# Fillers in two pauses, transforms ahead of a residual, an earlier read of the failed rows, mixes in three banks, bases between deltas

## The diff under test

TensorE gets small products whose results nobody reads (`keep_warm`): 12 ahead of the first product, 5 between the first transforms of phase 2 and the last tile of phase 1. The load of the residual of tile 14 goes behind the loads of transforms, context and FFN weights. In the last tiles of phase 1 the count of failed rows is made, and for the last tile read, sooner; VectorE's steps in tile 15 stand in another order, and the low half of the transforms goes from VectorE to GpSimd. ScalarE splits the first context and x1 ahead of a copy. In iteration 2 of phase 2 a transform goes ahead, with another bank, and the weights are split before the peaks are taken. In the tail the mixes use banks 6, 7, 5, 6 (before 6, 7, 6, 7), the last two spreads and the negated means go to GpSimd, bases are put between deltas, and VectorE writes the last tile, in place of ScalarE.

```diff
-PAIR_STEPS = 5
+PAIR_STEPS = 4
...
-        ps_w, ps_v = [ps[:, 1], ps[:, 6]], [ps[:, 2], ps[:, 1]]
+        ps_w, ps_v, ps_v_third = [ps[:, 1], ps[:, 6]], [ps[:, 2], ps[:, 1]], [ps[:, 2], ps[:, 7]]
...
-        ps_mix = [ps[:, 6 + j % 2, 0:BATCH * P // 2].rearrange("r (g a) -> r g a", g=BATCH) for j in range(NT // BATCH)]
+        ps_mix = [ps[:, (6, 7, 5, 6)[j], 0:BATCH * P // 2].rearrange("r (g a) -> r g a", g=BATCH) for j in range(NT // BATCH)]
...
+        def keep_warm(bank, stationary, moving, n):
+
+            for _ in range(n):
+                nc.tensor.matmul(bank[:, 0:P], lhsT=stationary, rhs=moving, start=True, stop=True)
...
             load_residual(NT - 3)
-            load_residual(NT - 2)
...
             load_context(2, 0)
+            load_residual(NT - 2)
             serve(0, 0)
...
                 turn_sparse(2)
+                if isinstance(n, int) and n == NT - 1:
+                    pe.wait_ge(st_lo, 3 * NT - 5)
+                    count_far(NT)
                 down(4, KI)
...
                 wait(pe, vhat_copied, m * 2)
-                if not isinstance(m, int) or m >= 3:
+                if not isinstance(m, int) or m > 3:
                     pe.wait_ge(spec_ready, m * 2 - 5)
-                three_rows(ps_v, [w[:, 1] for w in dfts], [w[:, p] for w in cs], v_done)
+                three_rows(ps_v_third if isinstance(m, int) and m == 3 else ps_v, [w[:, 1] for w in dfts], [w[:, p] for w in cs], v_done)
...
                 elif g == 4:
                     pe.wait_ge(h_kept, 2 * NT - 2)
                     pe.wait_ge(ds_kept, NT)
-                elif g == 5:
-                    pe.wait_ge(mix_spread, NT // BATCH)
                 elif g < 8:
-                    pe.wait_ge(zp_ready, NT // BATCH)
+                    pe.wait_ge(zp_ready, (3, 4, 2)[g - 5])
                 else:
...
                     turn_x2()
-                    base(3)
                     last_z_and_first8()
                     ffn_d()
+                    base(3)
...
                     spectra(m, p)
+                if isinstance(m, int) and m == 2:
+                    long_spectra(3, 1)
                 if beside:
...
-                if a and not (isinstance(m, int) and m + 1 >= NT):
+                if a and not (isinstance(m, int) and (m == 2 or m + 1 >= NT)):
                     long_spectra(m + 1, 1 - p)
...
+            pe.wait_ge(zeroed, 1)
+            keep_warm(ps_st, cand[:, 0:P], cand[:, 0:P], 12)
...
-            count_far(NT)
...
             iteration2(*FIRST2[0])
+            keep_warm(ps_corr, ident[:], ident[:], 5)
             iteration1(*LAST1[0])
...
             base(1)
-            base(4)
             pe.wait_ge(tail_step, 20 + NT)
             nc.tensor.transpose(ps_mixt, tail["mixw"][:], ident[:]).then_inc(mix_turned, 1)
             pe.wait_ge(wb_lo, 1)
-            for j in range(NT // BATCH):
-                if j == 0:
-                    pe.wait_ge(h_last, 2)
-                if j == 1:
-                    pe.wait_ge(h_copied, NT)
-                wait(pe, zp_ready, j - 1)
-
-                pe.wait_ge(mix_spread, j + 1)
+            def mix(j):
                 nc.tensor.matmul(ps_mix[j], lhsT=lime_raw[:], rhs=mix_rows[:, j * BATCH:(j + 1) * BATCH],
                                  start=True, stop=True).then_inc(mix_done, 1)
-            for g in range(NT):
-
-                if g == BATCH:
-                    for later in range(BATCH + 1, 8):
-                        base(later)
-                if g >= 8:
-                    base(g)
-                pe.wait_ge(zp_lo, g // BATCH + 1)
+            def delta(g):
+                pe.wait_ge(*((zp_lo, 1) if g < BATCH else (zp_lo_late, g // BATCH)))
                 nc.tensor.matmul(ps_last[g], lhsT=zps[:, g], rhs=wbs[:], start=False, stop=True).then_inc(delta_done, 1)
+            pe.wait_ge(h_last, 2)
+            pe.wait_ge(mix_spread, 1)
+            mix(0)
+            pe.wait_ge(h_copied, NT)
+            pe.wait_ge(mix_spread, 2)
+            mix(1)
+            base(4)
+            pe.wait_ge(mixt_copied, 1)
+            pe.wait_ge(mix_spread_late, 1)
+            mix(2)
+            pe.wait_ge(zp_ready, 1)
+            pe.wait_ge(mix_spread_late, 2)
+            mix(3)
+            for g in range(BATCH):
+                delta(g)
+            base(5)
+            base(7)
+            delta(4)
+            delta(5)
+            base(6)
+            delta(6)
+            delta(7)
+            for g in range(8, NT):
+                base(g)
+                delta(g)
...
-                def search_end():
+                def load_far():
+
+                    dve.wait_ge(far_counted, t + 1)
+                    nc.vector.tensor_copy(far_int[0:1], ps_far).then_inc(far_cast, 1)
+                    wait_apart(dve, far_cast, t + 1)
+                    return dve.value_load(far_int[0:1, 0:1], min_val=0, max_val=P)
+
+                def search_end(between=None):
...
+                    failed = between() if between else None
                     end.did(nc.vector.max(out=last8[:], in_=cand[:]))
...
+                def exact_search(failed=None):
+
+                    if failed is None:
+                        failed = load_far()
...
-                    search_end()
-                    exact_search()
+                    exact_search(search_end(between=load_far))
...
                     search_move(3)
+                    search_count()
                     split_sparse(1)
+                    times_up(1)
+                    split_sparse(2)
+                    times_up(2)
                     norm1_apply()
-                    times_up(1)
-                    times_up(2)
-                    search_count()
-                    split_sparse(2)
...
+                if isinstance(m, int) and m == 2:
+                    split_weights()
                 if b:
                     delay_peaks()
-                if c:
+                if c and not (isinstance(m, int) and m == 2):
...
+            nc.vector.memset(cand[:, 0:P], 0.0).then_inc(zeroed, 1)
...
-            dve.wait_ge(dft_hi, 1)
-            nc.vector.tensor_tensor(dfts[1][:], dft_raw[:], dfts[0][:].bitcast(F32), ALU.subtract).then_inc(dft_lo, 1)
...
-                    dve.wait_ge(tstat_step, before + 4)
-                    nc.vector.tensor_scalar(tneg[:, g:g + 2], tmv[:, g:g + 2, 0:1], -1.0, None, ALU.mult).then_inc(tstat_step, 1)
             dve.wait_ge(z_kept, NT)
             spread_mix(0)
             spread_mix(1)
             mix_z(0)
-            spread_mix(2)
-            spread_mix(3)
+            mix_z(1)
             mix_low(0)
-            mix_z(1)
             mix_z(2)
             mix_z(3)
             for j in range(NT // BATCH):
                 finish(j)
+            dve.wait_ge(tshifted, NT // 2)
+            dve.wait_ge(stored[BATCH - 1], 16 * (NT // BATCH - 1))
+            nc.vector.tensor_scalar(tout[:, BATCH - 1], ps_last[NT - 1], trstd[:, NT - 1, 1:2], tshift[:, NT - 1],
+                                    ALU.mult, ALU.add).then_inc(tout_last, 1)
...
                     copy_st(1)
-                    copy_st(2)
                     act.wait_ge(dft_in, 16)
                     nc.scalar.copy(dfts[0][:], dft_raw[:]).then_inc(dft_hi, 1)
+                    split_context(0, 0)
+                    split_x1(0, 0)
+                    copy_st(2)
...
+            act.wait_ge(mix_spread, 2)
+            nc.scalar.copy(mixt[:], ps_mixt[:, 1:P:2]).then_inc(mixt_copied, 1)
...
-                for g in range(j * BATCH, (j + 1) * BATCH):
+                for g in range(j * BATCH, min((j + 1) * BATCH, NT - 1)):
...
-            pool.wait_ge(up_done, NG * NT)
+            pool.wait_ge(dft_hi, 1)
+            low(dfts[1][:], dft_raw[:], dfts[0][:]).then_inc(dft_lo, 1)
             split_context(0, 0)
             split_x1(0, 0)
             split_context(1, 1)
+            pool.wait_ge(sparse, NT)
             iteration2(*FIRST2[0])
             iteration1(*LAST1[0])
-            pool.wait_ge(sparse, NT)
+            iteration1(*LAST1[1])
             pool.wait_ge(ffn_hi, 1)
             low(wfs[1][:], wf_raw[:], wfs[0][:]).then_inc(ffn_lo, 1)
-            iteration1(*LAST1[1])
             iteration2(*FIRST2[1])
             iteration1(*LAST1[2])
...
+            pool.wait_ge(mixt_copied, 1)
+            for j in range(2, NT // BATCH):
+                nc.gpsimd.tensor_tensor(mix_rows[:, j * BATCH:(j + 1) * BATCH], mixt[:].unsqueeze(1).to_broadcast([P, BATCH, P // 2]),
+                                        blocks[:, j * BATCH:(j + 1) * BATCH].unsqueeze(2).to_broadcast([P, BATCH, P // 2]),
+                                        ALU.mult).then_inc(mix_spread_late, 1)
+            pool.wait_ge(mix_spread_late, 2)
...
+                nc.gpsimd.tensor_tensor(tneg[:, pair], tmv[:, pair, 0:1],
+                                        minus_one[:].unsqueeze(2).to_broadcast([P, 2, 1]), ALU.mult).then_inc(trstd_step, 1)
```

(33 more changed lines are left out.)

## The computation

```python
# block 1: a gated MLP, I = 1376; the half of each row's s with the smallest |s| is set to 0
s = silu(x @ w_gate.T)
s[the k = I // 2 smallest |s| of each row] = 0
x = layernorm(x + (s * (x @ w_up.T)) @ w_down.T)
# block 2: correlation of x with ctx over 64 positions by Fourier transforms;
# the 8 largest delays of each channel, softmax over them, weighted sum of delayed ctx
x = layernorm(x + autocorrelation(x, ctx, ctx))
# block 3: linear layer and a low-rank part that is mixed by 8 experts
H = x @ W.T + b ; z = x @ A
logits = 0.5 * H[anchors, :8] / max|H[anchors, :8]| + 0.5 * d / max|d|      # d = z[anchors] @ LiMEs.T
p = softmax(logits); w = p * sigmoid((p - second largest p) / 0.5); w = w / (sum(w) + 1e-9)
x = layernorm(x + H + (z * (repeat(w, 2) @ LiMEs)) @ Bmat * 0.5)
```

## The kernel as it stood

| | before |
|---|---|
| time, median of 3 runs | 649.94 us (648.32 to 651.14) |
| time of the profiled execution | 650.21 us |
| its span | 648.4 us |
| mean granted TensorE clock | 0.978 |
| TensorE matmul busy | 609.5 us (94%) |
| VectorE busy | 493.7 us (76%) |
| ScalarE busy | 311.9 us (48%) |
| GpSimd busy | 223.6 us (34%) |
| TensorE in the chain that ended last | 82% |

### Profiler output for the unedited kernel

How to read it: one execution, slowest core, us unless ns; L and a number is a source line. 1 busy time by engine, 2 the same in 40 slices (tenths; PEclk the granted TensorE clock), 3 DMA queues, 4 the chain that set the end, 5 groups by cost and what they waited for, 6 DMA issues and landing times.

```text
span 648.4 us, 10577 instructions
## 1 busy us (share of the span) xinstructions
PE 609.5 (94%) x3064; PEld 472.6 (73%) x3064; DVE 493.7 (76%) x1387; ACT 311.9 (48%) x521; POOL 223.6 (34%) x282
## 2 busy tenths in 40 slices
PE   5999899999999999999999986979999999998885
PEld 4877788888888888888888874847776777765552
DVE  5687687687687687687687688679888898888375
ACT  6855553553553553553553554445454554533235
POOL 1561111111111111111111104657778687754334
PEclk9999899999999999999999999889999999999878
DMA  9610001001001001000001006563434434230006
GB/s 360 203 47 2 16 18 33 17 18 33 16 16 32 16 16 32 16 16 32 16 16 33 1 17 197 144 166 98 124 107 116 117 102 124 79 98 1 1 1 260
DMA packets 23668, 44.72 MB, mean 69 GB/s; under 512 B 5232, under 2 KB 6128, under 8 KB 23632
## 3 DMA queue, kind: packets, MB, share of 16 engines
q1 hardware_dynamic: 23632, 44.30, 22.7%
HBM read 23.31 MB, written 4.19 MB: 42 GB/s over the span
## 4 chain that ended last, share of the span: by engine, by line
PE 82%; DVE 6%; ACT 4%; issue 3%; POOL 3%; DMA 2%; ACTq 0%; SPq 0%; DVEq 0%; POOLq 0%
PE ps L426 16%; PE ps L427 16%; PE ps L428 16%; PE ps L795 5%; PE ps L773 5%; PE ps L438 4%; PE ps L738 4%; PE ps L618 3%; PE ps L707 2%; PE ps L760 2%; PE ps L559 2%; ACT side L1440 2%; PE ps L778 2%; PE ps L747 2%; DMA cx<-ctx_in_dram 1%
## 5 line engine op out<-in xcount | busy, mean ns | idle before, releaser
L1440 ACT ACTIVATE side<-mag,search 128x1376 int8<-128x1376 f32 x64 | 92.4, 1444 | 78.4 <-DVE search L936 40.3
L1647 POOL TENSOR_TENSOR stl<-x_all,sth 128x512 fp32r<-128x512 f32 x15 | 20.2, 1346 | 171.2 <-ACT sth L1405 154.4
L426 PE MATMUL ps<-wdh,sth 128*128 128x512 f32 (+1 forms) x176 | 73.5, 418 | 1.1 <-DVE stl L1032 1.1
L427 PE MATMUL ps<-wdl,sth 128*128 128x512 f32 (+1 forms) x176 | 70.9, 403 | 0.0
L428 PE MATMUL ps<-wdh,stl 128*128 128x512 f32 (+1 forms) x176 | 70.4, 400 | 0.0
L426 PE MATMUL ps<-wgh,sth 128*128 128x512 f32 (+1 forms) x180 | 68.1, 378 | 0.0
L426 PE MATMUL ps<-wuh,xsh 128*128 128x512 f32 (+1 forms) x180 | 68.1, 378 | 0.0
L427 PE MATMUL ps<-wgl,sth 128*128 128x512 f32 (+1 forms) x180 | 66.9, 372 | 0.0
L428 PE MATMUL ps<-wuh,xsl 128*128 128x512 f32 (+1 forms) x180 | 66.7, 371 | 0.0
L428 PE MATMUL ps<-wgh,stl 128*128 128x512 f32 (+1 forms) x180 | 66.7, 371 | 0.0
L427 PE MATMUL ps<-wul,xsh 128*128 128x512 f32 (+1 forms) x180 | 66.5, 370 | 0.0
(11 more groups left out here) (223 smaller groups left out, 1494.9 us busy)
## 6 DMA issues: line engine op xcount, KB each, us to landing
vhat<-vhat SPq DMA_DIRECT2D x32, 256.0 KB, 3.7
x_all<-xT_dram SPq DMA_DIRECT2D x16, 256.0 KB, 2.7
x_all<-x_dram SPq DMA_DIRECT2D x16, 256.0 KB, 2.8
cx<-ctx_in_dram SPq DMA_DIRECT2D x16, 256.0 KB, 2.9
khat<-vhat SPq DMA_DIRECT2D x32, 128.0 KB, 2.0
khat<-vhat SPq DMA_DIRECT2D x64, 64.0 KB, 2.0
out_dram<-tout SPq DMA_DIRECT2D x16, 256.0 KB, 2.1
x_all<-w_gateT_dram SPq DMA_DIRECT2D x4, 688.0 KB, 6.0
```

The lines of the kernel that those rows point to most:

```text
L426: nc.tensor.matmul(out_ap, lhsT=a[0], rhs=b[0], start=start, stop=False)
L427: nc.tensor.matmul(out_ap, lhsT=a[0], rhs=b[1], start=False, stop=False)
L1440: nc.scalar.activation(side[:], mag[:, p], ACT.Sign, bias=thr[:], scale=-1.0, accum_out=balance[:]).then_inc(balanced, 1)
L1647: return nc.gpsimd.tensor_tensor(out_ap, raw, hi.bitcast(F32), ALU.subtract)
```

## Measured

The kernel now needs 0.65% less time.

| | before | after |
|---|---|---|
| time, median of 10 runs each | 649.79 us (648.32 to 651.14) | 645.11 us (642.86 to 648.05) |
| ratio, 95% interval | | 0.9935 (0.9919 to 0.9952) |
| span of the profiled execution | 648.4 us | 644.2 us |
| its granted TensorE clock | 0.978 | 0.984 |
| TensorE busy | 609.5 us | 612.1 us |

The kernel became 4.7 us faster by the medians. The ratio is a measurement with an interval and not the quotient of the two medians, which is 0.9928 here; what the parts of the change are worth is told by such ratios. The timeline of the kernel after, at the seam between the phases, answers to the earlier trace rows; its columns are the same.

The account below looks back on a forecast made before the run. The seam and the tail set the end, with TensorE the limit in between. Seam 6 us, start 0.2 and tail 2.4 sum to 8.6 us off; likeliest time 641.8 us, range 638.0 to 646.5.

Parts of the forecast that it names:

- The seam: Between phase 1 and phase 2: sparse tile about 2.9 us sooner, plus 2.5 us and about 0.8 us of low clock; 6 us.
- first part: At the seam between the phases: VectorE makes the last sparse tile about 2.9 us sooner, by three things.
- The steps that GpSimd's splits had held: At the seam: two short steps, one 1.21 us long for eight columns, freed by GpSimd's splits running sooner; about 1.5 us.
- the split of the transforms, which left VectorE: At the seam, ahead of the last sparse tile: VectorE loses this split and its wait; put at 0.7 us.
- The register read: Before the branch, ahead of the last sparse tile: half of the 1.44 us around it to be hidden, 0.7 us.
- The low clock behind TensorE's pause at the seam: Behind the seam's pause: 5 us at granted clock 0.50 cost 2.5 us, edges about 0.8; shorter pauses and 5 fillers avoid it.
- The start: At the first products: fillers may raise the clock, but TensorE later waits 3.7 us for VectorE's split; counted 0.2 us.
- The tail: At the kernel's end: spreads leave VectorE, bases move, last two tiles written side by side; 2.4 us, not all adding up.
- The base that leaves the path ahead of the mixing weights: In the tail: one base no longer stands on the path ahead of the mixing weights; estimate 0.6 us.
- The strongest way to the other side: Seam and tail: register read costs VectorE 1.44 us, clock falls, fillers and GpSimd's list delay; 652 us; chance of slower 0.02.

## Review

### Why the prediction was right in its time, and wrong in where it comes from

The main cause of the gain is the tail. The changed tail put alone into the kernel before took 0.9957 of its time (0.9940 to 0.9974), 2.8 us less, where the whole change took 0.9935. The change with the tail of before put back took 0.9966 (0.9944 to 0.9988). So the tail is worth half to two thirds of the gain, and all the rest 1.4 to 2.2 us. Which part of the rest gives it is not shown. The new order of the work at the seam between phase 1 and phase 2, put alone into the kernel before, took 0.9995 (0.9976 to 1.0013). Without the 5 small products (fillers) at the seam the changed kernel took 0.9952 of before, and with the old order in iteration 2 of phase 2 it took 0.9951, each with an interval that overlaps that of the whole change.

- **The range and the direction held.** 645.11 us lies between 638.0 and 646.5, and the interval of the ratio, 0.9919 to 0.9952, is clear of 1. With its largest term wrong the time lies only 1.4 us inside the upper end, so the range held by its width. The likeliest time, 641.8, was 3.3 us too low. The terms of the forecast add up to 8.6 us, and 4.7 came. (8.6 us off the 649.94 us then known gives 641.3 us and not 641.8; the difference changes nothing here.)
- **The seam, forecast as 6 us, is the step that failed.** The order of the work gave 0.3 us alone by its ratio, and 1.6 us at the most by its interval; with the 5 fillers and the new iteration 2, which belong to the rest, it was 1.4 to 2.2 us. Its first part is right in kind: the last sparse tile came 2.0 us sooner, where 2.9 were forecast. The wait of 1.72 us for a transform load went. The steps that GpSimd's splits had held gave 1.8 us (1.21 to 0.23 and 0.94 to 0.17 us), and the split of the transforms, which left VectorE, about 1.0 us with its wait; but normalising tile 13 now fell beside a split of GpSimd and took 1.20 us where it had taken 0.54.
- **The register read hid nothing.** VectorE reads the count of failed rows into a register before a branch; the forecast put 0.7 us on reading it earlier. The idle time of 1.44 us in front of the last step, which makes the last sparse tile, became 0.68 us in front of the search for the eight largest and 0.71 us in front of the last step: by these rows it was divided, not hidden.
- **The low clock behind TensorE's pause at the seam, priced at 3.3 us, was mis-sized.** The fillers did hold the clock in the profiles: with them the wait was 1.38 us and the granted clock 1.00, without them the wait was 2.69 us and the clock 0.66 in the 5 us around and behind it. But VectorE's search for the peaks of tile 0 and the cross product of tile 1 started 9.8 and 15.4 us behind the last sparse tile with and without them. In the kernel before, at a clock of 0.50, they started 10.8 and 15.4 us behind it. So the low clock cost 1.0 us at the peaks and nothing at the cross product: TensorE's products were not what the cross product waited for.
- **What held it was not in the forecast.** The split of the FFN weights on GpSimd, 4.67 us, now ran beside VectorE's normalising of tile 14, which took 3.87 us and not 0.54. In the kernel before the normalising had waited 1.86 us for a GpSimd step behind the same split: it ended 9.0 us behind the sparse tile before, and 9.8 us after. Behind it stand the load of the last residual, which waits for that tile, and in the queue behind that load the transfers for the second cross product. With this split moved 15 us later the normalising took 0.54 us and the cross product of tile 1 started 2.3 us sooner after the sparse tile. The kernel did not gain by it (0.9955 of before, 0.9940 to 0.9971): in its profile the split in the new place held another step for 2.71 us, TensorE waited 5.66 us behind that and not 3.17, and the next layer norm started 1.9 us later after the sparse tile than without the move.
- The Trainium skill, page "SBUF — State Buffer", section "Who interferes with whom", says that VectorE and GpSimd share a pair of SBUF ports under an exclusive lock: a VectorE instruction with two inputs in SBUF, or one in a mode that takes both ports, contends with a GpSimd instruction that reads SBUF, and the one issued later is the one that waits. The traces agree: the normalising at 3.87 us, the subtraction of 64 elements per row at 2.71 us, and a subtraction with one operand in PSUM at its usual 0.65 us. In the kernel before it went the other way once: a GpSimd split that started 0.15 us behind VectorE's step for the last sparse tile took 2.59 us and not 1.29.
- **The start, forecast as 0.2 us,** is too small to be told. The changed kernel's profile is 0.27 us ahead at the first tile's sums, but these sums start at 64.9 to 65.4 us in the five profiles with the 12 start fillers and at 65.0 to 66.1 us in the four without. Without these fillers the changed kernel took 644.87 us, with them 645.11.
- **The tail, forecast as 2.4 us,** measured 2.8 alone (1.7 to 3.9). From the first spread of the mixing weights to the end of the span the three profiles with the tail of before took 25.9 to 27.0 us, and the six with the changed tail 23.6 to 25.0. The parts are best read where TensorE's clock was not low: the profile of the seam's order alone has the tail of before and took 26.0 us, that of the tail alone took 23.6. Of these 2.4 us, 0.9 lie between the first spread and the first sums of the tail, where two spreads went to GpSimd; 0.4 between the first and the last sums; and 1.1 behind the last sums.
- **The size of the tail is partly luck.** The base that leaves the path ahead of the mixing weights was to give 0.6 us and gave nothing: from the step that takes the magnitudes for the maxima to the first spread it took 10.0 us in the kernel before and 10.3 to 10.6 us in all other profiles. The step that makes the mixing weights took 0.29 us before and 1.37 after, beside a GpSimd instruction of 1.24 us; it took 1.1 to 1.4 us in every other profile too, also with the tail of before. In its place came 0.7 us that the forecast did not have: the span ended 3.3 us behind the start of the last store's issue before, and 2.6 us after. The change took the stores out of a loop on SyncE, and no run separates this from the rest of the tail.
- **The tail of the changed kernel's own profile is uneven.** Between the first spread and the first sums of the tail it took 5.9 us, where the tail alone took 4.6; TensorE's clock was 0.50 in the changed kernel there and 1.00 with the tail alone. So the whole change showed only 1.6 us behind the last tile of phase 2 in its profile.
- **The strongest way to the other side did not come.** It was that the earlier register read costs VectorE its whole 1.44 us, the clock falls all the same, and fillers and GpSimd's longer list hold the last tile and the tail, for 652 us. Two of its parts came: the read cost VectorE its whole time, and GpSimd's split held the normalising of tile 14. The clock did not fall at the seam in the profile of the changed kernel.

What stays open is how much of the 2.0 us at the last sparse tile reaches the end on the mean. In the profile of the seam's order alone 1.5 us were left at the second layer norm of tile 14, and its timed runs gave 0.3 us by the ratio, with 1.6 us still inside the interval. Its mean granted clock stayed at 0.980, as before. The worth of the 5 fillers is open too: 1.1 us by the ratios, within the intervals, and 0.1 us in the profiles. The mean granted clock speaks for them: 0.979 before, 0.980 with the order of the seam alone, 0.986 with the whole change, 0.980 without the 5 fillers. That the clock they hold is what the rest of the gain comes from is likely, but not shown.

### What to carry to other kernels

A stage that starts sooner is worth what the engine behind it can take up: before a clock or a wait is priced, look for the next thing that holds that stage, on the other engines too. A long GpSimd instruction stretched some of VectorE's instructions beside it until it ended, even one of 64 elements per row: those with two inputs in SBUF, and the normalising (TENSOR_SCALAR). Others were not stretched: one with an input in PSUM, and the search for the eight largest, which took 1.59 us beside a GpSimd split and 1.60 without. So the place of such an instruction has to be chosen by what VectorE runs there; moved blindly, it only moves the wait. In one serial chain at the very end, as in this tail, what was taken out of it showed in the time: 2.4 us in the profiles, 2.8 us (1.7 to 3.9) in the timed runs.

### What the runs showed of the hardware that was not expected

Behind some pauses the clock fell in one execution and not in another, with the same instructions up to there. After the same wait of TensorE near 75 us (2.24 us before, 2.26 after) the granted clock was 0.66 in the 5 us that follow in the profile of the kernel before, and 1.00 in that of the kernel after. It stayed at 1.00 as well in the profiles of the seam alone, whose instructions are those of the kernel before up to there, and of the changed kernel without its start fillers, and it fell (0.72) with the tail alone, whose instructions there are again those of before. Near 595 us, behind a wait of 1.96 us before and 1.95 us after, it was the other way round: 1.00 before, 0.66 after. Each fall was worth 1.5 to 1.7 us of the span, a third of what the whole change gave. The Trainium skill, page "TensorE: Matmul & The Clock Gate", section "What's actually happening", says of the start of a kernel that the number of matmuls at the low clock differs from run to run of the same kernel. The traces here show the like behind pauses in the middle: the clock fell near 75 us in 3 of the 9 profiles and near 595 us in 7 of them.

Over the 10 executions of the changed kernel the span follows the mean granted clock: 641.0 us at 0.992, 643.1 at 0.987, 646.2 at 0.982. These extremes are 5.2 us apart for 0.010 of the clock, and a straight line through all ten gives 4.0 us; 0.010 of 644 us would be 6.4 us, if every loss of clock reached the end. So more than half of a fallen clock reached the end. Its times spread by 5.2 us, those of the kernel before by 2.8, so one profile of each can't tell parts of a change of 1 to 2 us apart, and a lead should be read at several points of the two traces.
